# Attention over 64 units: when the q/k stacks and the input windows are loaded, and how many units are peeled off the loop

## What was changed

Of the peeled units at the end, two had the same work as those in the loop. They are no longer peeled: units 60 and 61 run in the loop, which goes round 30 times and not 29. The second half (heads 4 to 7) of the stacks of unit n + 2 is loaded at the end of unit n, after its last score; before, it was loaded in unit n + 1, after the first 16 of its 128 scores. The window of unit n + 2 is loaded at the start of unit n, so right behind that stack load; before, it was loaded in unit n - 1, after the first max rows of unit n. The wait for `v_made` moves along with the window, and the wait for `spared` stands before that for the scores.

```diff
--- before.py
+++ after.py
@@ -982,11 +982,11 @@
 
     for n, which in ((-2, (2,)), (-1, (1, 2)), (0, (0, 1, 2)), (1, (-1, 0, 1, 2))):
         unit(Pass(n, n % 2, n // 2), which)
-    if units > 6:
-        with engine.Fori(0, units // 2 - 3) as i:
+    if units > 4:
+        with engine.Fori(0, units // 2 - 2) as i:
             unit(Pass(2 * i + 2, 0, i + 1), (-1, 0, 1, 2))
             unit(Pass(2 * i + 3, 1, i + 1), (-1, 0, 1, 2))
-    for n, which in ((units - 4, (-1, 0, 1, 2)), (units - 3, (-1, 0, 1, 2)), (units - 2, (-1, 0, 1)), (units - 1, (-1, 0)), (units, (-1,))):
+    for n, which in ((units - 2, (-1, 0, 1)), (units - 1, (-1, 0)), (units, (-1,))):
         unit(Pass(n, n % 2, n // 2), which)
 
 
@@ -1186,15 +1186,12 @@
 
 
         def unit(p, which):
-            if 2 in which and 1 not in which:
+            if 2 in which:
+                if 0 in which:
+                    sp.wait_ge(v_made.sem, v_made.at(p.n, 3))
                 load_window(offset(p, 2))
-            if 1 in which and 0 not in which:
-                load_stack(p.to(1), 1)
             if 0 in which:
                 load_max(p, 1)
-                if 1 in which:
-                    sp.wait_ge(score_made.sem, score_made.at(p.n, 4 * QUAD))
-                    load_stack(p.to(1), 1)
                 if -1 in which:
 
                     sp.wait_ge(t1_done.sem, t1_done.at(p.n, -t1_done.per) if not isinstance(p.n, int) or p.n >= 2 else t1_done.at(0, 1))
@@ -1210,19 +1207,21 @@
                 for c in range(BLK):
                     sp.dma_start(spare[a.h, :, 128 * WIDE:2 * C2, NARROW * c:NARROW * c + NARROW].rearrange("r p x -> p r x"),
                                  packed[32 * c:32 * c + 32, :, :]).then_inc(spared.sem, 16)
+                sp.wait_ge(spared.sem, spared.at(a.n, 96))
                 if 1 not in which:
                     sp.wait_ge(prepared, 1)
                 if 0 in which:
                     sp.wait_ge(score_made.sem, score_made.at(p.n, QUAD * STEPS // 2))
-                sp.wait_ge(spared.sem, spared.at(a.n, 96))
                 load_stack(a, 0)
             if 1 in which:
-                sp.wait_ge(v_made.sem, v_made.at(p.to(1).n, 3))
                 load_max(p.to(1), 0)
-            if 2 in which and not (isinstance(p.n, int) and p.n == units - 3):
-                load_window(offset(p, 3))
             if 0 in which:
                 store_mixed(p, range(WIDE))
+            if 2 in which:
+                if 0 in which:
+                    sp.wait_ge(score_made.sem, score_made.at(p.n, QUAD * STEPS))
+                load_stack(offset(p, 2), 1)
+
         run_units(sp, units, unit)
         for stored in t1_stored:
             sp.wait_ge(stored.sem, stored.at(units, 0))
```

## The program it belongs to

```python
t = pat.reshape(B, C * 9, H * W).transpose(0, 2, 1)
t = t + _dmha(_ln2(t), Wr, Wqkv, Wp, bp)        # C2 = 144, 8 heads of 18, N_CHUNKS = 4
...
xr = x @ Wr.T
qkv = (xr @ Wqkv.T).reshape(B, N, 3, NUM_HEADS, hd).transpose(2, 0, 3, 1, 4)
q, k, v = (qkv[i].reshape(B, NUM_HEADS, N_CHUNKS, n, hd) for i in range(3))
attn = jax.nn.softmax(jnp.einsum('bhcnd,bhcmd->bhcnm', q, k) * scale, axis=-1)
o = jnp.einsum('bhcnm,bhcmd->bhcnd', attn, v)
...
return o.transpose(0, 2, 3, 1, 4).reshape(B, N, C2) @ Wp.T + bp
```

## Where the time went without the edit

| | |
|---|---|
| median of 3 runs | 13246.19 us (13241.61 to 13255.16) |
| the profiled execution: its time, its span | 13255.16 us, 13253.2 us |
| mean granted clock | 0.976 |
| busy, share of the span: PE / DVE / ACT / POOL | 94% / 73% / 59% / 20% |
| PE busy in 9000 to 9245 us, one loop iteration or so | 242.40 of 245.00 us |
| DMA share, rate there | 0.30, 69 GB/s |

### Its profile

The page is one execution under the profiler, slowest core; times in us unless marked ns, Lnnn a source line. Parts: engine busy times, 40 slices in busy tenths (PEclk is TensorE's granted clock), DMA queues, the critical chain, the costliest instruction groups (busy, mean ns, idle before and its releaser), DMA issues. The chain is left out here.

```text
span 13253.2 us, 257145 instructions
## 1 busy us (share of the span) xinstructions
PE 12506.8 (94%) x76092; PEld 5291.8 (40%) x76348; DVE 9713.0 (73%) x18034; ACT 7869.9 (59%) x14774; POOL 2687.5 (20%) x2692
## 2 busy tenths in 40 slices
PE   6999999999997399999999999999999999999899
PEld 3454454445454133333333333333333333333233
DVE  7888888888888577777777777777777777777311
ACT  4666666666665166666666666666666666666411
POOL 3444444445454000000000000000000000000144
PEclk9999999999999599999999999999999999999999
DMA  3101011010101532232232223223223223332354
GB/s 76 22 15 22 15 22 21 16 22 15 22 15 42 140 70 65 65 74 64 67 72 69 65 69 73 66 65 74 64 66 73 65 69 70 70 68 64 73 122 108
DMA packets 853438, 773.50 MB, mean 58 GB/s; under 512 B 587076, under 2 KB 621348, under 8 KB 840740
## 3 DMA queue, kind: packets, MB, share of 16 engines
q1 hardware_dynamic: 850468, 747.29, 25.1%
q10 hardware_dynamic: 1536, 8.39, 0.3%
HBM read 510.50 MB, written 244.96 MB: 57 GB/s over the span
## 5 line engine op out<-in xcount | busy, mean ns | idle before, releaser
L1504 DVE TENSOR_REDUCE a_big<-a_mp 128x1 f32<-128x512 f32 x8192 | 5225.9, 685 | 1909.9 <-PE a_mp L1338 1905.2
L1424 ACT ACTIVATE a_ex<-a_sc 128x512 f32<-128x512 f32 x8192 | 4426.8, 601 | 2026.5 <-PE a_sc L1326 1935.5
L1326 PE MATMUL a_sc<-a_qs,a_ks 111*128 111x512 bf16 x8192 | 3138.0, 384 | 83.2 <-issue 72.3
L1338 PE MATMUL a_mp<-a_ks,a_qs 108*128 108x512 bf16 x8192 | 3141.4, 384 | 33.4 <-DMA a_ks<-qk_parts 26.1
L849 DVE TENSOR_TENSOR r_prod<-r_pg,r_win 128x512 f32<-128x512 f32 x3584 | 2319.6, 683 | 526.5 <-PE r_pg L583 268.0
L1352 PE MATMUL a_po<-a_ex,a_va 128*32 128x512 f32 x16384 | 2199.9, 609 | 1.4 <-ACT a_oc L1430 0.7
L1326 PEld LDWEIGHTS a_sc<-a_qs,a_ks 111*128 111x128 bf16 x8192 | 798.0, 98 | 2590.6 <-ACT a_ex L1424 1785.3
L1240 POOL TENSOR_TENSOR a_pieces<-a_left,a_pieces 128x512 bf16<-128x512 f32 x256 | 295.8, 1156 | 7422.1 <-ACT a_pieces L1410 7422.1
L524 POOL TENSOR_TENSOR r_prod<-r_temp,r_win 128x512 f32<-128x512 f32 x1024 | 1215.6, 1208 | 1393.1 <-PE r_pl L632 613.0
L587 PE MATMUL r_pg<-r_ident,r_spread 128*128 128x128 f32 x9216 | 1198.6, 279 | 112.3 <-DVE r_prod L849 93.5
L587 PEld LDWEIGHTS r_pg<-r_ident,r_spread 128*128 128x128 f32 x9216 | 1008.4, 142 | 567.8 <-DVE r_prod L849 260.7
(11 more groups left out here) (192 smaller groups left out, 11673.9 us busy)
## 6 DMA issues: line engine op xcount, KB each, us to landing
a_qs<-qk_parts SPq DMA_DIRECT2D x768, 144.0 KB
a_ks<-qk_parts SPq DMA_DIRECT2D x768, 144.0 KB
qk_parts<-a_pieces SPq DMA_DIRECT2D x128, 768.0 KB, 5.2
f_t<-mixed SPq DMA_DIRECT2D x48, 1536.0 KB, 16.6
a_tw<-second SPq DMA_DIRECT2D x512, 128.0 KB, 6.4
mixed<-a_t SPq DMA_DIRECT2D x256, 256.0 KB, 2.2
r_win<-first SPq DMA_DIRECT2D x128, 280.5 KB, 5.3
a_zw<-layered SPq DMA_DIRECT2D x192, 144.0 KB, 2.8
```

The costliest lines, as they stand in the source:

```text
L1326: pe.matmul(sc[k % BANKS][:, :], ks[0:KROWS + NPART, p.h, head, 128 * kb:128 * kb + 128], qs[0:KROWS + NPART, p.h, head, CHUNK * qb:CHUNK ...
L1338: pe.matmul(mp[k % BANKS][:, :], qs[0:KROWS, p.h, head, 128 * q:128 * q + 128], ks[0:KROWS, p.h, head, CHUNK * half:CHUNK * half + CHUNK], ...
L1424: nc.scalar.activation(ex[:, k % RING, :], sc[k % BANKS][:, :], ACT.Exp, scale=scale).then_inc(exped.sem, 1)
L1504: nc.vector.tensor_reduce(big[:, x % 2, k // 2:k // 2 + 1], mp[k % BANKS][:, :], AX_X, ALU.max).then_inc(maxed.sem, 1)
```

## Expected

TensorE was taken to bound the attention phase. One more jump 3 us, the window in the prologue 2 us and the burst at the jumps 3 us sum to 8 us more, 13254 us, range 13238 to 13288 us.

## Timing with the edit

The edit cost 1.6% of the run time.

The changed kernel takes 13452.51 us (median of 4 runs, 13446.22 to 13472.08) against 13248.51 us of the kernel before on the same chips: 1.0156 times, 95% interval 1.0139 to 1.0174. It is 204 us slower. The profiled execution has a span of 13457.6 us at a mean granted clock of 0.969 (before: 13253.2 us, 0.976).

The account below looks back on a forecast made before the run.

Parts of the forecast that it names:

- TensorE sets the time in attention, and nothing waited for the moved transfers: Attention phase: TensorE busy 196.97 of 200 us; the change moves only transfers on SyncE's queue that nothing waited for.
- The window comes in time, some 19 us after the last score, and costs at most 2 us once: Window behind twelve stack transfers: in time with 6 us or more to spare; prologue, behind two stacks, 2 us once.
- One more jump costs 3 us: Attention loop's end: two peeled units move into the loop, adding one jump back, 3 us (124.44 against 121.36 us).
- The burst costs 0.1 us at each of 30 jumps, 3 us in all: Loop's jumps back: new stack burst runs as engines jump and fetch instructions; 0.1 us on each of 30, 3 us.
- If it goes wrong, TensorE's gap doubles, 13333 us: Loop's jumps: burst holds up the fetch, doubling TensorE's 2.74 us gap at 30 jumps, 13333 us; chance of slower 0.14.

## Looking back

### Why the prediction was wrong

The forecast was 13254 us, with a range up to 13288 us; measured are 13452.51 us. The forecast gave 0.82 to a time that stays the same, which meant within 2%; that 1.56% lies inside is luck, as the step below is off by a factor of over 60.

The main cause: the change puts twelve transfers, 1.73 MB at some 120 to 130 GB/s, right behind the last score of a unit, and behind every second unit the loop jumps back. Behind a jump instructions are fetched (the trace shows instruction packets there), and ScalarE and VectorE now need theirs while the DMA engines work on that burst. ScalarE stands for a mean of 10.4 us where it stood for 4.65 us, the three score banks stay full, and TensorE waits for it 5.04 us at each jump (131.1 us in 26 times, before 5.0 us in all). The rest of the 6.9 us, 2.0 us, fits TensorE's clock, which stays at its lower level some 7 us longer. 29 jumps of 6.9 us, and 4.0 us for the one jump more, make the 204 us. With the burst moved alone the kernel took 13444.7 us; with the longer loop, the window at the start of the unit and the stack at its old place 13252.92 us; with the burst kept at the unit's end but away from the jumps 13250.91 us; with the burst held until ScalarE had done four exponentials behind the jump 13254.2 us; the kernel before took 13253.71 us beside them. So that the burst at the jump is the cause is shown; that it works by holding up the instruction fetch is the reading that the packets below support.

Point by point:

- **TensorE sets the time in attention, and nothing waited for the moved transfers.** Right. A unit without a jump takes 120.87 us before and after. There, moving the twelve transfers changes nothing.
- **The window comes in time, some 19 us after the last score, and costs at most 2 us once.** Right. In the loop it landed 6.5 to 13.7 us after its issue (median 11.4 us), and no projection matmul of the loop waited for it. In the prologue one waited 0.72 us, where 2 us had been allowed. SyncE took 7.1 us to issue the stack at the jump of 8160 (8160.01 to 8167.14), where 5 us had been set; the slack took that up.
- **One more jump costs 3 us.** The mechanism holds, the size is 4.0 us (124.87 - 120.87, means over the loop). The 3 us came from a single pair of spacings (124.44 and 121.36 us), of rows that come 6.4 us behind the unit's first score and are shifted by the jump themselves. With the loop of 30 rounds and the stack at its old place, the kernel could not be told from the one before (ratio 0.9999, 0.9989 to 1.0008). The forecast set 30 jumps; a loop of 30 rounds jumps back 29 times.
- **The burst costs 0.1 us at each of 30 jumps, 3 us in all.** This is the step that failed. That the burst meets the instruction fetch was named, and even given as the strongest way to a slower kernel, but the 0.1 us had no row behind it; it measures 6.9 us at each of 29 jumps, 200 us and not 3.
- **If it goes wrong, TensorE's gap doubles, 13333 us.** The right place, the wrong engine. TensorE's gap did not grow (a mean of 2.6 us before, 2.5 us after); ScalarE's did, from a mean of 4.65 us to 10.4 us, and TensorE then waited for it. ScalarE ends its last exponential 0.6 us after TensorE's last score, and VectorE the maxima of the unit 1.4 us after that, so they come to the jump later and deeper in the burst, whose data moves from 0.9 us after its first issue. Whether that is why TensorE is spared is not shown. The trace of the kernel before showed the place to look: at the jump ahead of 8081.14 ScalarE stood for 4.42 us and VectorE for 2.84 us, longer than TensorE's 2.74 us, and only TensorE was costed. ScalarE had little to spare: its first exponential ended at 8083.84, and TensorE needed that bank at 8085.68, 1.8 us later.

A trap lay in the kernel before: in the middle of a unit its DMA engines ran at a share of 0.80 for 16 us and TensorE stayed fully busy. From and to, length, busy us of PE, PEld, DVE, ACT, POOL, granted clock, DMA share, GB/s:

```profile
8100.00:8116.00 16.00, 16.00 (x83) 5.68 (x80) 10.80 (x21) 9.74 (x22) 0.12 (x1) 1.00 0.80 139
```

So traffic costs nothing here in straight code, and that says nothing about a jump. The trace has the fetches as packets of its instruction queues. The lines of the DMA view in 5 us behind the last score, before (8078:8083) and then after (8160:8165):

```profile
q8 instruction: 2, 0.03, 3.1%
q14 instruction: 3, 0.02, 1.8%
```

```profile
q1 hardware_dynamic: 268, 0.50, 38.1%
q14 instruction: 2, 0.02, 2.4%
q8 instruction: 1, 0.02, 1.4%
```

Five instruction packets then move in 5 us before; after, three do, beside 268 packets of data. The same count at every jump, in the 9 us from 3.2 us ahead of the unit's first score: seven packets at each of the 28 jumps before, four or five at each of the 29 after, and seven again at each of the 29 with the burst kept away from the jumps. With the first four transfers alone at the jump it was five to seven. So the packets come later when there is a burst beside them. The Trainium skill, Runtime: NRT & Kernel Launch, section "Instruction fetch mechanics", says that a taken branch to a target outside the two pages held makes the engine fetch that page by DMA before it goes on; the trace agrees, with TensorE's 2.74 us for issue at a jump and these packets. The Trainium skill, DMA: Bandwidth & Descriptors, section "Queues, rings and completion order", says that each DMA engine takes turns between its queues a whole packet at a time; by that rule a fetch would queue behind data, which fits the later packets, but no run here shows the turns.

What stays open: which of the instruction packets belongs to which engine, so that the fetch is held up is read from the "issue" gap, the packets and the runs together, and not seen directly. Whether the packets wait for the DMA engines, for the memory or elsewhere was not tested either. How the 6.9 us divide was not tested on its own, but the jumps before give the clock's price: with the clock at the lower level for 6.8 us (five jumps) the spacing was 126.04 us, and without a fall (six jumps) 123.99 us. That is 0.30 us for each us at the lower level, and the estimate for the 7.1 us more after is 2.1 us. The wait grew by 4.85 us (5.04 less 0.19 before), which leaves 2.0 us of the 6.9.

### What to carry to other kernels

A burst of transfers that costs nothing in straight code can cost 7 us where a loop jumps back, because the instruction packets that follow a jump then share the DMA engines with the burst and come later (seven in 9 us without the burst, four or five with it). Don't tie a large load to the last work of a loop round: hold it until the slowest engine has done some work of the next round (here four exponentials, so 8 us later, left no difference to the kernel before, 13254.2 us against 13253.71 us), or put it at a boundary without a jump. When costing a jump, look at all engines, not only at the one that bounds the stage, and compare the spacing of one event per unit with and without a jump: it gave the whole loss of 204 us.

### What the runs showed of the hardware

- A jump back costs this kernel a mean of 4.0 us with the DMA engines nearly idle (share 0.03) and 10.9 us with a burst of 1.7 MB or more starting there.
- With the DMA engines idle TensorE's clock fell at 22 of 28 jumps and was at the lower level for a mean of 3.3 us a jump; a jump without the fall cost 3.1 us (123.99 - 120.87). With the burst it fell at all 29 jumps, for a mean of 10.4 us.
- The loss by the burst levels off: 3.3 us at 0.58 MB, 5.7 us at 1.0 MB, 6.9 us at 1.73 MB and at 2.16 MB.
- SyncE's issuing can be slowed too: a stack transfer that takes 0.33 us to issue took up to 1.40 us in the burst at the jump of 8160, and 0.31 to 0.33 us in the one held until past the jump. A jump is not needed for it: in the prologue of the changed kernel one took 2.86 us.
